# Attention with PSUM product banks handed out by age, and single banks for the narrow score blocks

### Which function is being tuned?

```python
# block 0: softmax attention
scores = jnp.einsum('bhqd,bhkd->bhqk', Q, K) / scale
scores = jnp.where(causal, scores, jnp.float32(-jnp.inf))
attn = jax.nn.softmax(scores, axis=-1)
out = jnp.einsum('bhqk,bhkd->bhqd', attn, V)
...
# block 1: squared products of normalised features
attn = jnp.einsum('bqhd,bkhd->bhqk', q, k) ** 2
attn = jnp.where(mask, attn, 0.0)
o = jnp.einsum('bhqk,bhkd->bqhd', attn, v)
z = jnp.sum(attn, axis=-1)
o = o / (jnp.swapaxes(z, 1, 2)[..., None] + EPS)
```

### What does the change do?

Banks of "max", "ms" and "st" steps go to the choice whose last taking lies furthest back, in place of counters. Maxima may take any of the six banks 0 to 3, 6 and 7 throughout, where before they had only 6 and 7 once the scores had begun. All score pairs may be any of three, where the first three groups of the first attention had two. A score block of tile 4 to 7, at most 512 columns wide, takes one bank. The transposes "otr" keep banks 6 and 7, and the order of steps is untouched.

```diff
-        bank, bank_free, last_reader = {}, {}, {}
+        bank, bank_free, last_reader, last_taken = {}, {}, {}, {}
+
+        def oldest(choices):
+            return min(choices, key=lambda banks: max(last_taken.get(k, -1) for k in banks))
 
         def take(key, banks, reader, label):
             bank[key] = banks[0]
             waits = []
             for k in banks:
+                last_taken[k] = len(bank)
...
             last_reader.clear()
-            rows_out = pairs_out = 0
+            last_taken.clear()
+            rows_out = 0
...
-            scores_begun = L == 1
             for st in STEPS[L]:
                 key = (L, b) + st
-                scores_begun = scores_begun or st[0] == "st"
-                narrow = (6, 7) if scores_begun else (6, 7, 0, 1, 2, 3)
-                wide = ((0, 1), (2, 3), (6, 7)) if L == 1 or st[1] == NQ - 1 else ((0, 1), (2, 3))
+                narrow = [(k,) for k in (6, 7, 0, 1, 2, 3)]
+                wide = ((0, 1), (2, 3), (6, 7))
                 if st[0] == "max":
...
-                        take(key + (c,), (narrow[rows_out % len(narrow)],), max_red, key + (c,))
-                        rows_out += 1
+                        take(key + (c,), oldest(narrow), max_red, key + (c,))
...
-                    take(key, (narrow[rows_out % len(narrow)],), mt_ready, key)
-                    rows_out += 1
+                    take(key, oldest(narrow), mt_ready, key)
...
-                    take(key, wide[pairs_out % len(wide)], reader, key)
-                    pairs_out += 1
+                    take(key, oldest(wide if st[2] < 4 else narrow), reader, key)
...
+        def scores_of(key, k):
+            if k >= 4:
+                return PS[:, bank[key], k * P - 512:512]
+            return PS[:, bank[key]:bank[key] + 2, :].rearrange("p a c -> p (a c)")[:, k * P:S]
...
-                        src = PS[:, bank[key]:bank[key] + 2, :].rearrange("p a c -> p (a c)")[:, k * P:S]
+                        src = scores_of(key, k)
...
-                            to = bank[key] + c
+                            to = bank[key] + (c if k < 4 else 0)
                             ins = pe.matmul(PS[:, to, lo - 512 * c:512], keys[:, pair, k * P:(k + 1) * P], Q[:, pair, lo:hi],
                                             start=True, stop=True)
```

### Where does the old version spend its time?

The page is one execution under the profiler, slowest core; times in us unless marked ns, Lnnn a source line. Parts: engine busy times, 40 slices in busy tenths (PEclk is TensorE's granted clock), DMA queues, the critical chain, the costliest instruction groups (busy, mean ns, idle before and its releaser), DMA issues.

```text
span 2217.2 us, 31090 instructions
## 1 busy us (share of the span) xinstructions
PE 1881.3 (85%) x9994; PEld 1393.4 (63%) x9994; DVE 1326.5 (60%) x3190; ACT 671.5 (30%) x1215; POOL 607.0 (27%) x922
## 2 busy tenths in 40 slices
PE   4799878987289999952787788699999999999998
PEld 3554465445278898942544643478878877887886
DVE  7776267654633333356654645676676666667667
ACT  2445543554222222224654555310010011001000
POOL 5212251224636453025333423310101001010100
PEclk8899998998589999975899889799999999999999
DMA  9100000001323331121000000100000000000001
GB/s 363 40 3 2 2 1 2 2 3 64 119 84 113 96 110 52 31 82 40 1 1 1 1 1 1 53 22 26 19 20 29 19 20 19 29 19 20 29 9 38
DMA packets 57370, 87.94 MB, mean 40 GB/s; under 512 B 6548, under 2 KB 40854, under 8 KB 57240
## 3 DMA queue, kind: packets, MB, share of 16 engines
q1 hardware_dynamic: 51000, 61.35, 8.3%
q0 software_dynamic: 6240, 24.91, 3.4%
HBM read 56.74 MB, written 29.49 MB: 39 GB/s over the span
## 4 chain that ended last, share of the span: by engine, by line
PE 71%; DVE 14%; ACT 6%; issue 4%; POOL 3%; DMA 2%; SPq 0%; DVEq 0%; POOLq 0%; ACTq 0%
PE PS L1650 47%; PE PS L1780 6%; PE PS L1767 6%; PE PS L1687 4%; DVE MP L1253 3%; ACT PR L978 2%; PE PS L1738 2%; POOL slot_mem L819 1%; PE PS L1877 1%; DVE AC L1583 1%; ACT KA L950 1%; PE PS L1661 1%; DMA ON<-slot_mem,IX 1%; PE PS L1671 1%; PE PS L1691 1%
## 5 line engine op out<-in xcount | busy, mean ns | idle before, releaser
L1583 DVE SCALAR_TENSOR_TENSOR AC<-PS,WP,AC 128x256 f32<-128x256 f32 x896 | 392.6, 479 | 204.8 <-PE PS L1650 199.6
L1650 PE MATMUL PS<-EH,XH 128*128 128x512 f32 x1024 | 410.1, 400 | 0.3
L1650 PE MATMUL PS<-EH,XL 128*128 128x512 f32 x1024 | 404.6, 395 | 0.0
L1650 PE MATMUL PS<-EL,XH 128*128 128x512 f32 x1024 | 404.4, 395 | 0.0
L978 ACT ACTIVATE PR<-PS 128x1024 f32<-128x1024 f32 (+4 forms) x448 | 269.5, 654 | 235.5 <-PE PS L1767 233.4
L783 POOL TENSOR_SCALAR_AFFINE_SELECT PR<-PR 128x128 f32<-128x128 f32 x512 | 148.2, 294 | 393.4 <-ACT PR L978 321.2
L866 POOL TENSOR_TENSOR EL<-ER,EH 128x1024 fp32r<-128x1024 f32 x32 | 77.4, 2419 | 638.9 <-ACT EH L1075 638.9
L1253 DVE TENSOR_REDUCE MP<-PS 128x1 f32<-128x512 f32 (+3 forms) x384 | 197.8, 552 | 73.9 <-PE PS L1691 49.7
L1650 PEld LDWEIGHTS PS<-EH,XL 128*128 128x128 f32 x1024 | 193.0, 188 | 45.5
L1650 PEld LDWEIGHTS PS<-EH,XH 128*128 128x128 f32 x1024 | 193.1, 189 | 45.3 <-DVE AC L1583 2.0
L1650 PEld LDWEIGHTS PS<-EL,XH 128*128 128x128 f32 x1024 | 193.3, 189 | 42.1
(11 more groups left out here) (289 smaller groups left out, 3013.7 us busy)
## 6 DMA issues: line engine op xcount, KB each, us to landing
slot_mem<-OT SPq DMA_DIRECT2D x68, 256.0 KB, 3.2
ER<-in_ew SPq DMA_DIRECT2D x64, 256.0 KB, 2.9
R<-in_w POOLq DMA_DIRECT2D x12, 896.0 KB, 5.1
RW<-in_w POOLq DMA_DIRECT2D x6, 896.0 KB, 5.6
XT<-slot_mem SPq DMA_DIRECT2D x39, 128.0 KB, 2.1
slot_mem<-YO SPq DMA_DIRECT2D x39, 128.0 KB, 1.7
R<-in_w SPq DMA_DIRECT2D x4, 896.0 KB, 7.0
X<-in_x SPq DMA_DIRECT2D x1, 2048.0 KB, 11.8
```

The costliest lines, as they stand in the source:

```text
L1583: dve.scalar_tensor_tensor(out=acc, in0=PS[:, 2 + t % 4, e * D:(e + 1) * D], scalar=weights[:, t, e:e + 1], in1=acc, op0=ALU.mult, op1=ALU ...
L1650: ins = pe.matmul(out_, a, w, start=first and n == 0, stop=last and n == len(pairs) - 1, skip_group_check=True)
```

### How fast was the old version?

| | us |
|---|---|
| median of 3 runs (2215.57 to 2217.96) | 2217.28 |
| the profiled execution, its own time | 2218.85 |
| the profiled execution, span of the trace | 2217.2 |
| TensorE busy | 1881.3 (85%) |
| VectorE busy | 1326.5 (60%) |
| ScalarE busy | 671.5 (30%) |
| score products, L1767, two groups | 131.6 and 128.4 |
| value products, L1780 | 151.9 |
| row maxima, L1253 | 197.8 |

### What was expected?

TensorE was taken to bound the first attention while maxima run between scores; elsewhere slack was partly waits for banks. 8 us from the second attention plus the first's last groups sum to 10, 9 taken: 2208 us, between 2200 and 2217.

### What happened to the run time?

Run time stayed within half a per cent, down by 0.39%.

The kernel after takes 2207.73 us, the median of six runs (2205.43 to 2209.78), against 2216.43 us of six runs of the kernel before (2215.16 to 2218.5). The ratio is 0.9961, with a 95% interval of 0.9948 to 0.9974. The span of the profiled execution fell from 2217.2 to 2208.1 us.

What follows compares the result with a forecast made beforehand.

Steps and rivals of the forecast that it cites:

- Eight groups of the second attention, 1 us each: Second attention: with six single banks the waits for banks go, each group gains about 1 us, eight groups give 8 us.
- Value products waiting for the mask take back most of the 0.82 us: Second attention: value products need a mask hanging on the same VectorE work, so of the 0.82 us wait about 0.3 counts.
- The transposes' wait on banks 6 and 7 stays: Output transposes: their wait on banks 6 and 7 stays, since those banks are still fixed for them.
- Last groups of the first attention, 1 us each: First attention's last head groups: slack is larger, TensorE busy 29.54 of 34.00 us, so 1 us each is won.
- Its other groups nothing net: First attention, maxima between scores: TensorE busy 43.20 of 45.00 us, at most 1.8 us a stretch to win, nothing net.
- The way to a slower kernel: First attention: score pairs behind unreduced maxima, 0.1 us at some 190 steps, costs 19 us against 8 won, 2228 us; slower 0.11.

### Why the prediction came out right, and which of its terms were off

The main cause of the measured outcome is that TensorE may run further ahead of the engines that empty its banks in the narrow tiles (4 to 7) of the second attention. With the change made in that attention alone the kernel took 2203.71 us (ratio to before 0.9937, 0.992 to 0.9953); with narrow blocks still in single banks but only three of them it took 2217.34 us (0.9994, 0.998 to 1.0007). The prediction of 2208 us, 9 below, met the measured 2207.73, but through terms whose errors offset each other: the mechanism in the second attention was right, the agreement to a fraction of a microsecond was luck.

*Eight groups of the second attention, 1 us each.* The direction and mechanism were right, the size too small. From value product to value product the four groups of a batch won 1.77, 1.00, 2.22 and 1.47 us, 6.46 together, so about 13 us in two batches where 8 were counted. The step that failed was to take one group for all: the second group, whose timeline was read, is the one with the smallest gain. It won the 1.00 us forecast in other portions than were counted: 0.18, 0.51 and 0.31 us in three tiles, where 0.3, 0.34, 0.23 and a little from the normalisation had been added up. The first group, which has no output transposes in the way, won more, and the third also lost a wait of 1.69 us for the normalisation of banks 6 and 7.

*Value products waiting for the mask take back most of the 0.82 us.* Right: a score block had waited that long for VectorE's squares of the block three before it. Now the four score blocks of that tile do not wait for a bank, TensorE waits 0.95 us for the mask instead, and the tile gained 0.17 us where about 0.3 was counted. This fits what a fifth and a sixth bank were worth: with the change in the second attention alone and its narrow blocks in banks 0 to 3 only, the kernel took 2201.46 us, and the first group gained 1.80 us with four banks and 1.81 with six. The Trainium skill, in "Perfetto Trace Analysis", section "Matmul Optimizations", advises making use of all 8 PSUM banks. For the narrow score blocks here the measurement says otherwise: from a batch's first value product to its last ones a rotation over six banks took 88.90 us and one over four 86.66. A value product stands behind every fourth block and waits for a mask, and the fifth and sixth bank are those that the output transposes need.

*The transposes' wait on banks 6 and 7 stays.* Right for the most part: with six banks they still waited 1.20 us in the second group, as before, though in the fourth 0.71 us became 0.23. They did not wait at all once the blocks left 6 and 7 alone.

*Last groups of the first attention, 1 us each.* Too small. From the last value products of the third group to those of tile 6 of the fourth, a kernel with the old bank order there and a granted clock of 1.00 in its first tile step took 22.72 us in the first batch, the whole change 20.94: 1.8 us a batch.

*Its other groups nothing net.* As a sum they lost about 2 us a batch, and the picture was wrong. From the first value product to the last of the third group a batch won 0.1 us, behind which lie 3.3 us won in each group's narrow tiles and 3.9 to 4.3 lost in the next wide ones; before the first value product it lost 2.2 us (7.94 to 10.16). The reading that TensorE, busy 43.20 of 45.00 us in one stretch there, could win at most 1.8 us in it failed. With the maxima kept out of the score pairs in the wide tiles, 44.51 us between two value products of that stretch became 41.14; and the narrow tiles of the second group, 19.78 us of which TensorE read as busy for 18.35, became 3.3 us shorter with the change as it was. TensorE's busy rows cover part of its waits for banks; most of those waits stand ahead of its weight loads: of 27.1 us of idle time ahead of maximum products that ended with VectorE's reductions in one batch before, 25.3 were the weight loads'.

*The way to a slower kernel.* The prediction feared that score pairs in the first attention would stand behind maxima that VectorE had not reduced. It named the right place and the wrong engine. Score pairs did come to wait there, but hardly for unreduced maxima (1.9 us of idle time in a batch): they waited for ScalarE (16.5 us of idle time before, 32.8 after), since maxima split the pairs and 22 of 48 wide blocks were handed the pair just used. Keeping maxima out of the score pairs in the wide tiles alone brought the kernel to 2185.64 us, ratio 0.9858 (0.9841 to 0.9874); so sharing the banks there cost some 22 us, more than the whole change won. The maxima had come to wait for ScalarE too (18.9 us of idle time in a batch with the change, 3.0 with the banks kept apart); how much of the 22 us belongs to them and how much to the pair just used was not separated.

What stays open: the terms sum to about 12 us, of which the medians show 8.7 (5.8 to 11.5 by the interval). The rest was not traced to a cause. In the profiles the four batches became 14.2 us shorter together, and all that lies outside them 5.1 us longer, in stretches of up to 1.2 us each; in three kernels with the old bank order in the first attention it was 0.9 to 2.5 us longer. One of these stretches, from the first maximum product of the first batch to its first score product, took 73.3 us with the change against 72.4, but 73.6 in one of those three kernels. The clock is a second open point. In the first tile step of the first attention's last group it was lower in both batches of the profile before, which cost 3.2 us together, and in neither batch after; in the three kernels with the old bank order there it was lower in three batches of six. Whether the change has a part in that is not known. Which part of the narrow tiles' gain in the first attention comes from maxima having six banks and which from single-bank scores was not separated either.

### What carries over to other kernels?

How many buffers a producer may fill ahead counts only up to the next step in its own queue that waits for the consumer: read that step first, and keep spare banks for whoever is tied to fixed ones. When one pool serves requests of one bank and of two, the oldest single bank can break up every pair, and the oldest whole pair may then be the one just used; keep the sizes apart, or check the reuse distance of every request. And read the timeline of more than one repetition before multiplying: four groups of the same code won between 1.00 and 2.22 us.

### What did the runs show of the hardware?

TensorE's busy share said little about how much could be won. These are the narrow tiles of the first attention's second group, from the value products of tile 2 to those of tile 6, before and after:

```profile
core 0: us, PE busy (x) PEld busy (x) DVE busy (x) ACT busy (x) POOL busy (x), PEclk, DMA share, GB/s
181.39:201.17 19.78, 18.35 (x114) 9.37 (x113) 14.62 (x34) 7.38 (x16) 5.00 (x17) 1.00 0.02 4
```

```profile
187.09:203.53 16.44, 16.32 (x115) 8.89 (x114) 12.96 (x32) 7.37 (x16) 4.71 (x16) 1.00 0.02 5
```

Before, TensorE read as busy for 18.35 of 19.78 us, which left 1.43 us; the stretch became 3.34 us shorter at the same granted clock and with as many matmuls, so some 2 us of the busy time had been waiting. The Trainium skill, "Perfetto Trace Analysis", section "Identifying the Most-Contended Engine", says that matmul busy share is a poor measure of the distance from the limit and names two others in its place: the weight loads' busy share, and the arithmetic done as a share of the peak. The trace agrees on the first point: the matmuls were busy 93% of the stretch before the change, and yet it became 17% shorter. The weight loads were busy 47% of it before (9.37 of 19.78 us) and 54% after.

The granted clock explains one difference that the bank order inside the step does not. The first tile step of the last group of the first attention took 5.58 us in the profile before and 3.91 in the one after:

```profile
243.88:249.46 5.58, 5.39 (x26) 1.71 (x25) 0.00 (x0) 3.18 (x6) 1.18 (x4) 0.69 0.00 0
```

```profile
247.53:251.44 3.91, 3.71 (x25) 1.57 (x24) 0.00 (x0) 3.20 (x6) 1.18 (x4) 1.00 0.02 4
```

The mean granted clock there was 0.69 before and 1.00 after. A kernel whose first attention is that of before, and whose second takes four single banks for its narrow blocks, had 1.00 there in its first batch and took 3.90 us:

```profile
245.39:249.29 3.90, 3.69 (x25) 1.57 (x24) 0.00 (x0) 3.17 (x6) 1.18 (x4) 1.00 0.00 0
```

So 1.7 us of that batch belong to the clock and not to the order of banks inside that step.
